# Softmax attention: a unit's first products of probabilities and V placed between the two score tiles of a pair

## The edit

The two halves of `weigh` for key tile 0 no longer follow the score pairs of key tile 1. The first half now stands between the scores of heads 2 and 3 of key tile 1; the second half stands between the scores of heads 0 and 1 of key tile 2. From key tile 2 on the order is as before: `weigh` of the key tile before follows each score pair. What is computed is the same.

```diff
+SPLIT_WEIGHS = {(1, 1): 0, (2, 0): 1}
...
                             scores(u, kt, 2 * i)
+                            if (kt, i) in SPLIT_WEIGHS:
+                                weigh(u, 0, SPLIT_WEIGHS[kt, i])
                             scores(u, kt, 2 * i + 1)
-                            if kt or u:
+                            if kt > 1 or kt == 0 and u:
                                 weigh(u if kt else u - 1, (kt - 1) % KT, i)
```

## The program it belongs to

```python
scores = jnp.einsum('bhqd,bhkd->bhqk', q, k)
attn = jax.nn.softmax(scores.astype(jnp.float32), axis=-1).astype(query.dtype)
ctx = jnp.einsum('bhqk,bhkd->bhqd', attn, v)
```

## The kernel as it stood

| what | value |
|---|---|
| median of 3 runs | 1348.54 us (1341.75 to 1349.55) |
| profiled execution: time, span | 1344.21 us, 1342.4 us |
| softmax attention in the span | about 418 to 1121 us |
| PE, DVE, ACT busy over the span | 1111.6, 1057.2, 890.5 us |
| VectorE `halfmax` reductions (L1763) | 512 of 1219 ns |
| ScalarE exponentials (L1748) | 1024 of 595 ns |
| `weigh` matmuls (L1622) | 4096, busy 334.3 us |
| `p_m` / `p_s` matmuls (L1595 / L1611) | 1024 each, busy 209.4 / 213.3 us |
| granted PE clock, 450 to 600 us | 1.00 |

### Profiler output for the unedited kernel

The page is one execution under the profiler, slowest core; times in us unless marked ns, Lnnn a source line. Parts: engine busy times, 40 slices in busy tenths (PEclk is TensorE's granted clock), DMA queues, the critical chain, the costliest instruction groups (busy, mean ns, idle before and its releaser), DMA issues. The chain is left out here.

```text
span 1342.4 us, 23506 instructions
## 1 busy us (share of the span) xinstructions
PE 1111.6 (83%) x8588; PEld 551.3 (41%) x8588; DVE 1057.2 (79%) x1699; ACT 890.5 (66%) x1624; POOL 471.9 (35%) x634
## 2 busy tenths in 40 slices
PE   4765499997747999999989999989999895969990
PEld 3542277776412333332323333323333232758870
DVE  4786767766678999998899988999898962767663
ACT  4432344443615898887878887878878784858870
POOL 1024155555700312312206104033022173376662
PEclk9887799999767999998989998989999997989995
DMA  6993000000380232321002000111000012568745
GB/s 246 408 409 125 0 1 0 0 0 1 109 322 28 85 105 67 115 104 25 3 25 82 33 3 24 49 41 49 26 2 2 1 66 99 221 247 277 266 170 188
DMA packets 51100, 135.12 MB, mean 101 GB/s; under 512 B 9946, under 2 KB 16242, under 8 KB 46896
## 3 DMA queue, kind: packets, MB, share of 16 engines
q1 hardware_dynamic: 34912, 81.11, 17.4%
q10 hardware_dynamic: 10064, 39.85, 7.5%
q0 software_dynamic: 6016, 12.74, 2.7%
HBM read 62.87 MB, written 72.25 MB: 101 GB/s over the span
## 5 line engine op out<-in xcount | busy, mean ns | idle before, releaser
L1763 DVE TENSOR_REDUCE halfmax<-p_m 128x2 f32<-128x1024 f32 x512 | 600.7, 1219 | 50.7 <-PE p_m L1595 44.9
L1748 ACT ACTIVATE prob<-p_s 128x512 f32<-128x512 f32 x1024 | 551.7, 595 | 112.4 <-PE p_s L1611 91.8
L1622 PE MATMUL p_out<-prob,Vs 128*32 128x256 f32 x4096 | 334.3, 399 | 23.9 <-ACT xn L1711 16.1
L1595 PE MATMUL p_m<-K,Q 48*128 48x512 bf16 x1024 | 209.4, 406 | 47.7 <-DVE halfmax L1763 30.8
L1611 PE MATMUL p_s<-Q,K 51*128 51x512 bf16 x1024 | 213.3, 388 | 1.2 <-DMA Q<-mrows 0.8
L1622 PEld LDWEIGHTS p_out<-prob,Vs 128*32 128x32 f32 x4096 | 82.1, 109 | 202.0 <-issue 119.6
L1595 PEld LDWEIGHTS p_m<-K,Q 48*128 48x128 bf16 x1024 | 49.7, 93 | 251.0 <-issue 143.9
L900 POOL TENSOR_TENSOR mid_parts<-hT,mid_parts 128x512 fp32r<-128x512 f32 x64 | 83.7, 1308 | 91.8 <-ACT mid_parts L825 91.8
L2062 POOL DMA_INDIRECT results<-scaled,index x92 | 96.2, 1046 | 53.0 <-DVE scaled L2102 29.3
L1611 PEld LDWEIGHTS p_s<-Q,K 51*128 51x128 bf16 x1024 | 84.4, 95 | 42.3 <-ACT prob L1748 21.1
L1471 POOL TENSOR_TENSOR mparts<-top,ones 128x16 bf16<-128x16 f32 x32 | 7.7, 241 | 252.5 <-DVE top L1769 230.2
(11 more groups left out here) (420 smaller groups left out, 1806.8 us busy)
## 6 DMA issues: line engine op xcount, KB each, us to landing
slot_rows<-fill ACTq DMA_DIRECT2D x1, 33800.0 KB, 88.3
w_ring<-packed_weights SPq DMA_DIRECT2D x23, 1026.5 KB, 5.2
got<-slot_rows SPq DMA_DIRECT2D x23, 520.0 KB, 5.9
packed_weights<-parcel SPq DMA_DIRECT2D x8, 1024.0 KB, 5.0
Q<-q_parts SPq DMA_DIRECT2D x64, 96.0 KB
K<-k_parts SPq DMA_DIRECT2D x64, 96.0 KB
parcel<-in_L_ffn_W SPq DMA_DIRECT2D x16, 256.0 KB, 5.3
q_parts<-part SPq DMA_DIRECT2D x4, 768.0 KB, 4.7
```

The costliest lines, as they stand in the source:

```text
L1595: last = nc.tensor.matmul(pair_of(("top", u, n))[:, par * GN:(par + 1) * GN], Q[rows_of, q, pair, at:at + P], K[rows_of, q, pair, kh * GN: ...
L1622: last = nc.tensor.matmul(p_out[32 * h:32 * h + 32, part * HQ:(part + 1) * HQ], Vs[:, quad(u) % 2, kt, h, :], prob[:, kt % 2, h, part * HQ ...
L1748: nc.scalar.activation(prob[:, kt % 2, h, :], score_tile(4 * kt + h)[:, :], ACT.Exp).then_inc(s_exp, 1)
L1763: nc.vector.tensor_reduce(halfmax[:, u % 2, n, :], pair_of(("top", u, n))[:, :].rearrange("p (a s) -> p a s", a=2), AX_X, ALU.max).then_in ...
```

## Timing with the edit

Run time went up by 1.4%.

| | before | after |
|---|---|---|
| median | 1348.03 us (4 runs, 1341.75 to 1349.55) | 1363.59 us (4 runs, 1360.03 to 1365.75) |
| ratio after / before | | 1.0136, 95% interval 1.0115 to 1.0157 |
| span of the profiled execution | 1342.4 us | 1362.7 us |
| softmax attention, first to last copy of p_out | 682.7 us | 698.1 us |

The ratio is not that of the two medians, which differ by 15.6 us, a ratio of 1.0115.

What follows compares the result with a forecast made beforehand. It took VectorE and ScalarE to run at nearly one pace in attention, the reductions fixing it, so all three engines pay for PE's hole. Saving 0.2 us in each of 31 units, 6 us, gave 1342 us; 1329 to 1354 in 8 of 10.

Steps and rivals of the forecast that it cites:

- The hole in PE's stream, the wait for the copy of p_out, is filled: Near a unit's start, the first product with V waits 0.64 us; top pair and first score tile would fill it.
- 0.13 us is saved in a unit, up to 0.38; I take 0.2: First product to second top pair of key tile 2: 2.92 to 2.79 us; 0.38 if ScalarE's missing gap sets the pace.
- the lone score tile with the top pair next to it: In the 2.79 us sum for key tile 2: 0.23 us for a lone score plus 0.23 us for the top pair.
- 0.2 us for each of 31 units, 6 us: Over the whole softmax attention: the same 0.2 us saving was taken in each of 31 units, 6 us together.
- Nothing in the rest of the unit absorbs the gain: Behind the filled hole, reductions fix the pace, so the rest of the unit keeps the 0.2 us saving.
- The strongest way to a slower kernel: Late split scores make exponentials wait for them and the delayed second product: 0.3 us lost per unit, about 1358 us.

## Review

### Why the prediction was wrong

The forecast was 1342 us; 1363.59 us were measured. The main cause of the loss: in the 12 of 32 units that also do routing work of the mixture of experts (routed units; the other 20 are called plain), PE's granted clock stays at 1.2 GHz longer with the new order. In the attention of the profiled executions PE spent 78.5 us at half clock instead of 37.5. The price of such a microsecond can be read in unit 18, a routed one: at half clock a half key tile takes 1.98 us, at full clock 1.18, so 0.80 / 1.98 = 0.40 us are lost for each. 41 us more at half clock cost 41 x 0.40 = 16 us of the 20.6 us by which the routed intervals (copy of p_out to copy of p_out) became longer. The plain ones give back 20 x 0.26 = 5 us, and the attention is 15.4 us longer. The median of the launches rose by 15.6 us. The spans of the two profiled executions differ by more, 20.3 us; the rest stands outside the attention, 3.4 us of it ahead, where the second has 14 us more at half clock.

- **"The hole in PE's stream, the wait for the copy of p_out, is filled": right where there is a hole.** That wait was 15.4 us in 24 units and has no row after the change.
- **"0.13 us is saved in a unit, up to 0.38; I take 0.2": right in mechanism and near in size, for units at full clock.** They went from 20.26 to 20.01 us. The span from the first product to the second top pair of key tile 2 was forecast at 2.79 us from 2.92; it is 525.42 - 522.76 = 2.66 us. The term that was too large is the lone score tile with the top pair next to it: both start at 523.33 us, so a lone tile on one half of the rows runs beside a top product.

```profile
522.76 0.64 PE L1625 MATMUL p_out<-prob,Vs 128*32 128x256 f32 x8
...
523.33 0.39 PE L1614 MATMUL p_s<-Q,K 51*128 51x512 bf16 x1
523.33 0.60 PE L1598 MATMUL p_m<-K,Q 48*128 48x512 bf16 x2
523.65 0.39 PE L1614 MATMUL p_s<-Q,K 51*128 51x512 bf16 x1
...
525.42 0.39 PE L1598 MATMUL p_m<-K,Q 48*128 48x512 bf16 x2
```

- **"0.2 us for each of 31 units, 6 us": this is the step that failed.** It took one plain unit, read at full clock, for all 31. Its own row of waits counts 24 in the 30 units that start after 450 us. The six without a wait are routed ones with a longer gap: in units 10, 18 and 26 VectorE's routing work leaves PE idle for 2.09 us right ahead of the reordered place, ScalarE's copy is done in that time, and nothing is left to fill; in units 13, 21 and 29 the gap is 3.4 to 4.4 us. Around these gaps the clock falls, so that much of the new order runs at half clock. The trace of before showed it: the granted clock was 0.93 to 0.95 in the windows from 600 to 700 us against 1.00 before them. With the new order in the 20 plain units alone the kernel took 1334.57 us against 1344.43; in the 12 routed units alone, 1365.21 against 1344.43. The forecast held for the first kind and had the wrong sign for the second.
- **"Nothing in the rest of the unit absorbs the gain": right for the plain units,** which kept 0.26 us each; in the routed units the clock outweighed it.
- **The strongest way to a slower kernel was named as exponentials waiting for late scores and for the late second product, 0.3 us in each unit, 1358 us.** Near in time, wrong in cause: plain units lost nothing. With the order altered in the routed units only, with the two products late but behind whole pairs, the kernel took 1346.99 us against 1345.43 (interval of the ratio 0.9996 to 1.0027); with the products inside the two score pairs before those, not late, 1359.51 against 1345.43.
- **Is it the clock, or the order's own cost at half clock?** Mostly the clock, but both. The interval starting in unit 11 takes 22.05 us at 1.00 in the old order, 23.78 at 0.93 with the products inside the pairs but not late, and 24.99 at 0.86 with the whole change. The order's own cost shows behind the gap in unit 18: three top pairs, three score pairs and three products, all at half clock, take 5.94 us in the old order and 6.63 us in the new one, 0.69 us more. A least-squares fit over the 11 routed intervals of all eight traces (a length for each interval, a price of half-clock time, a cost for each order) gives 0.38 us for a microsecond at half clock and about 0.4 us in an interval for the order of the change: 41 x 0.38 + 11 x 0.4 = 20 us, against the 20.6 measured. The fit is an estimate.

What is settled is where the loss arises (with the new order in the 20 plain units alone the kernel gains 9.9 us, in the 12 routed ones alone it loses 20.8) and through what (more time at 1.2 GHz, and for a smaller part lone tiles that cost more at half clock). Less sure is which part of the order keeps the clock down. Behind the three gaps of 2.09 us the half-clock time is 30.7 and 34.1 us in the two kernels with the order of the change there, 23.9 in both with split pairs that are not late, and 6.8 to 17.1 in the four with whole pairs; so the split lengthens those stretches, and lateness on top of it lengthens them further. For the rest of the 41 us this is not shown. With the products late but behind whole pairs in all units, the half-clock time of a launch rose by 27 us with no pair split at all, while the same order in the routed units alone left it where it was. In those two kernels PE runs the same rows in the same order from unit 10 into unit 11, 1.5 us apart, and the clock fell again in one of them only: the order at a place does not by itself decide whether the clock falls there. So the parts need not add up, and they do not: plain units alone (-9.9 us) and routed units alone (+20.8 us) sum to +10.9 us, not to the measured 15.6.

Why split pairs delay the return of the clock stays open. PE shows almost no idle time in the stretches of unit 18 in either order; with split pairs it runs one score tile where a pair ran side by side, so less work is in the array at a time. That is a reading of the timeline that no run isolated.

### What to carry to other kernels

Before a saving per iteration is multiplied by the number of iterations, cut the trace into iterations and sort them by length and granted clock; a reordering that is free of cost at full clock can be dear where PE has just stood idle. Matmuls that run side by side on different rows of the array are better kept adjacent in such places: here splitting them cost 0.69 us in one place at half clock, where it cost less than it gained at full clock. When an edit helps one kind of iteration and hurts another, apply it to the first alone: here that turned a loss of 1.4% into a gain of 0.6%.

### What the hardware showed unexpectedly

- PE stayed at half clock for 10.2 us (unit 18 after the change) while it was busy for 10.07 us of the 10.16 behind the gap; in the old order the same unit was back after 6.8 us, with the same 2.09 us of idle time ahead. The page "TensorE: Matmul & The Clock Gate" of the Trainium skill, Part 1, says that the throttled state is the default and that activity releases it. This trace agrees as far as the fall after an idle gap goes, but a busy PE was not enough for a quick return: the two orders differ in what PE was busy with.
- A gap of 2.09 us was enough for a fall in 23 of 24 cases (three units, eight kernels). It was not needed for one: with the late, unsplit order in all units the clock fell at 656.05 us, where the longest wait of PE in the 26 us since its gap of 2.09 us was 0.53 us; in another kernel, with the same rows 1.5 us earlier, it did not.
- A lone score tile and a top pair started in the same 0.01 us (523.33 us), so a product on half of the rows can run beside its neighbour of another group.
